# Order of the first and second layer's blocks in the two FFN stages of a macaron transformer layer

**Trace summary.** The page is one execution under the profiler, slowest core; times in us unless marked ns, Lnnn a source line. Parts: engine busy times, 40 slices in busy tenths (PEclk is TensorE's granted clock), DMA queues, the critical chain, the costliest instruction groups (busy, mean ns, idle before and its releaser), DMA issues. The chain is left out here.

```text
span 266.2 us, 7414 instructions; the slowest of 8 cores (259.8 to 266.2 us)
## 1 busy us (share of the span) xinstructions
PE 236.1 (89%) x2799; PEld 210.1 (79%) x2799; DVE 188.3 (71%) x528; ACT 155.3 (58%) x409; POOL 98.2 (37%) x260
## 2 busy tenths in 40 slices
PE   6874987889767999999999999999999998677894
PEld 6754975889646988988988989889889878465883
DVE  2566456647669598799799789799799775456353
ACT  2325382424617958948948959769679675023221
POOL 8801309100637437537447447356463000000000
PEclk9999799569856999999999999999999999999799
DMA  6999520000000000000000000000000000000001
GB/s 139 265 283 325 183 66 0 4 0 0 0 0 4 0 2 4 1 2 1 0 5 0 0 4 4 1 2 0 2 2 1 2 0 2 2 1 1 5 2 39
DMA packets 3203, 9.04 MB, mean 34 GB/s; under 512 B 480, under 2 KB 2400, under 8 KB 2784
## 3 DMA queue, kind: packets, MB, share of 16 engines
q1 hardware_dynamic: 3168, 8.58, 10.9%
HBM read 8.31 MB, written 0.26 MB: 32 GB/s over the span
## 5 line engine op out<-in xcount | busy, mean ns | idle before, releaser
L888 ACT ACTIVATE a_prob<-a_prob,a_neg_max 128x1024 f32<-128x1024 f32 (+3 forms) x64 | 52.7, 826 | 28.1 <-DVE a_neg_max L988 28.1
L988 DVE CUSTOM_DVE_ANT_0 a_prob<-a_ring,dist,a_null_min 128x512 f32<-128x512 f32 (+1 forms) x64 | 44.6, 735 | 6.7 <-PE a_ring L763 6.7
L771 PE MATMUL a_ring<-ident,a_prob 128*128 128x128 f32 x320 | 41.1, 276 | 1.6 <-DVE a_probT L974 1.6
L771 PEld LDWEIGHTS a_ring<-ident,a_prob 128*128 128x128 f32 x320 | 35.7, 141 | 5.5 <-issue 3.2
L789 PEld LDWEIGHTS a_outT<-a_probT,a_v 128*64 128x64 f32 x640 | 34.8, 137 | 2.8 <-issue 2.6
L789 PE MATMUL a_outT<-a_probT,a_v 128*64 128x128 f32 x640 | 36.9, 274 | 0.0
L881 ACT COPY a_probT<-a_ring 128x512 f32<-128x512 f32 (+1 forms) x56 | 26.3, 563 | 8.0 <-PE a_ring L771 8.0
L654 POOL TENSOR_TENSOR a_unit<-a_vectors,a_rnorm 128x512 f32<-128x512 f32 x22 | 22.4, 1044 | 21.1 <-DVEq L1046 19.9
L678 POOL TENSOR_TENSOR a_square<-a_vectors 128x512 f32<-128x512 f32 x21 | 21.9, 1041 | 18.1 <-ACT a_vectors L909 16.1
L817 PE MATMUL a_ring<-wh,a_xh 128*128 128x256 f32 (+2 forms) x72 | 25.2, 350 | 1.0 <-DVE a_xl L1074 1.0
L974 DVE COPY a_probT<-a_ring 128x512 f32<-128x512 f32 (+1 forms) x40 | 21.7, 575 | 5.9 <-PE a_ring L771 5.9
(11 more groups left out here) (170 smaller groups left out, 455.7 us busy)
## 6 DMA issues: line engine op xcount, KB each, us to landing
w<-in_W SPq DMA_DIRECT2D x2, 2048.0 KB, 14.0
w_all<-in_w_qkv SPq DMA_DIRECT2D x1, 1728.0 KB, 21.5
x<-in_x SPq DMA_DIRECT2D x2, 256.0 KB, 4.4
wo<-in_w_out SPq DMA_DIRECT2D x1, 512.0 KB, 3.7
wqT<-in_w_qT SPq DMA_DIRECT2D x1, 512.0 KB, 4.6
dist<-in_dist SPq DMA_DIRECT2D x1, 512.0 KB, 6.1
out_x<-x SPq DMA_DIRECT2D x1, 256.0 KB, 2.3
small<-in_small SPq DMA_DIRECT2D x1, 69.5 KB, 4.0
```

The lines of the kernel that those rows point to most:

```text
L771: ins = nc.tensor.transpose(bank[:, P * (j % 4):P * (j % 4) + P], prob[t][:, h, P * j:P * j + P], ident[:, :])
L888: nc.scalar.activation(p, p, ACT.Exp, bias=neg_max[a][:, t, h:h + 1], scale=-1.0, accum_out=row_sum[a][:, t, h:h + 1]).then_inc(exp_done[t ...
L988: nc.vector.tensor_tensor_reduce(out=prob[t][:, h, first:end], in0=bank[:, 0:end - first], in1=dist[:, N - wide(t) + first:N - wide(t) + e ...
```

**Timings so far.**

| | us |
|---|---|
| time, median of 3 runs (lowest to highest) | 268.27 (267.73 to 268.59) |
| the profiled execution's own time | 268.05 |
| its span, slowest core (core 7); all cores | 266.2; 259.8 to 266.2 |
| PE busy | 236.1 (89%) |
| DVE busy | 188.3 (71%) |
| ACT busy | 155.3 (58%) |
| POOL busy | 98.2 (37%) |

**Task.**

```python
def ffn(x, Wc, bc, W1, b1, W2, b2):            # 32 experts, 4 sets, expert size 32, model size 128
    grouped = x.reshape(b, s // 32, 32, 128)
    logits = einsum('bntd,des->bntes', grouped, Wc) + bc + tie
    perm = (logits == max(logits, over t))      # each expert and set takes one token of a group of 32
    permuted = einsum('bntd,bntes->bnesd', grouped, perm)
    inner = relu(einsum('bnesd,esdf->bnesf', permuted, W1) + b1)
    result = einsum('bnesf,esdf->bnesd', inner, W2) + b2
    return einsum('bnesd,bntes->bntd', result, perm)

# x: (4, 1024, 128), float32
x = x + 0.5 * ffn(layernorm(x), ...)
x = x + attention(layernorm(x), ...)            # 16 heads of 64, causal, ALiBi, 2 null keys
x = x + 0.5 * ffn(layernorm(x), ...)
```

**Modification.** In `ffn`, used by both FFN stages, `first(2)` is issued in front of `second_of(0)` instead of behind it. The other lines and the other engines' lists are as they were.

```diff
             first(0)
             first(1)
+            first(2)
             second_of(0)
-            first(2)
             second_of(1)
             first(3)
             second_of(2)
             second_of(3)
```

**Effect.** Run time went up by 0.98%.

| | before | changed |
|---|---|---|
| time, median of 12 runs each | 267.86 us (266.93 to 268.96) | 270.85 us (268.85 to 271.73) |
| ratio to before, 95% interval | | 1.0098 (1.0078 to 1.0118) |
| span of the profiled execution, slowest core | 266.2 us | 269.4 us |
| span, mean of the 8 cores | 263.3 us | 266.7 us |
| first FFN, from the first L242 record to attention's first row, mean of cores | 23.68 us | 24.80 us |

The change makes the kernel 1.0% slower (the ratio has an estimate of its own, a little under the quotient of the two medians, 1.011). Of the 3.4 us that a core loses on average, 2.5 are lost in the second FFN, 1.1 in the first, and none in attention.

A forecast was written before the change was run, and what follows sets the result against it. TensorE was taken to set the pace around the change, with the first FFN ending on other engines. Gains of 0.5 and 0.76 us, summed to 1.3 of 268.27 us, gave 267.0 us, 8 times in 10 between 265.7 and 267.9.

The forecast's parts named there:

- fits into the idle time whole: First FFN: a 0.76 us first-layer block moved into TensorE's 1.40 us idle time brings the rest of its list 0.76 us earlier.
- Nothing is added, in matmuls, copies or bytes: Both FFN stages: the reordering was taken to add no work of these kinds to the kernel.
- Back to back except where they wait for ScalarE to write hb: Around the change, TensorE's second-layer matmuls were said to pause only for hb, after the first two blocks.
- What the move gives in the second FFN: Second FFN: the 0.76 us block fills 0.80 us of idle time almost whole; all 0.76 us reach the end.
- The bonus: Less idle time ahead of second-layer records might keep the granted clock up, for up to 1.6 us per stage; only a little counted.
- The first FFN: Stage ends on the chain hb, wh, wl, then attention; VectorE's keep steps let through roughly 0.5 of 0.76 us.
- The rival: Last stage, slowest core: two more second-layer blocks at half clock, +1.6 us each, giving 270.2 us; slower overall had chance 0.07.

**Why the prediction was wrong.**

Forecast was 267.0 us, 1.3 us faster; measured were 270.85 us, 3.0 us (1.0%) slower than before.

The main cause: TensorE ran out of instructions. Its instructions come in blocks of 128 matmul records with their 128 weight loads, and in the second FFN a new block could be executed 3.0 to 3.5 us after the block before it had been begun. A block of small first-layer matmuls runs through in 1.3 us. In the kernel before, the wait for hb and up to 16 slower second-layer records stood between, and the end of the block in the second FFN fell among the last of those, about 3.7 us after the first record at full clock, when the next block was there. With the third first-layer block in front it fell inside that block, 1.4 us after the first record, and TensorE stood idle for 1.4 to 2.2 us on all eight cores. Two runs show it from both sides. With the changed order and 22 tiny matmuls ahead of the stage, which move the block's end from record 143 to record 99, the stop was gone and the second FFN took 14.18 us in place of 17.85, the whole kernel 267.74 us. With the order of before and 6 tiny matmuls, which make the block end 12 records sooner, a stop of 0.18 to 1.12 us appeared on all eight cores, and the stage took 0.7 to 1.2 us longer even on cores at full clock. The whole kernel took 270.82 us, of which a part is lower clock that had set in before that stop.

Point by point:

- **The step that failed**: that the third block, 0.76 us of work, "fits into the idle time whole, so the rest of TensorE's list comes 0.76 us earlier". It was costed by its records' durations, and the idle time was read as free for any work. The idle time was also the time in which the next instructions came, and nothing in the sum stood for them. In place of 0.76 us earlier, the second layer began 2.10 us later in the second FFN (4.22 against 2.12 us after the first record, means of cores).
- **"Nothing is added, in matmuls, copies or bytes"** was true and not enough: 16.4 KB of instructions had to come in the same order, but were wanted about 2.2 us sooner (1.4 in place of about 3.7 us after the first record).
- **"Back to back except where they wait for ScalarE to write hb"**, as the forecast had TensorE's second-layer matmuls around the change, was not so in the trace of the kernel before: on six cores they stopped on "issue" behind record 315 of the first FFN, for 0.27 us on the slowest core and up to 2.31 us on another. These stops could have been read before the change was made.
- **What the move gives in the second FFN** (0.76 us forecast) was there behind the stop, and larger. From the second layer's first record to the end a core at full clock took 13.06 us before (15.18 less 2.12) and 12.06 in the changed order (15.74 less 3.68 on core 1; 14.18 less 2.12 in the run with the block's end moved): 1.00 us.
- **The sum there**: +2.10 (stop) - 1.00 (moved block) + 1.39 (more time at the lower clock) = +2.49 us, the measured 17.85 less 15.36. The clock's part is what is left over the full-clock times: 17.85 - 4.22 - 12.06 = 1.57 after, 15.36 - 2.12 - 13.06 = 0.18 before. So of the 2.49 us the stop, less the move's gain, makes 1.10, and the clock the larger part.
- **The bonus** of a clock that stays up had the wrong sign. Less idle time was meant to keep it; the stop made more. The clock was low in this stage on seven cores, against one before: on four it fell within the stop, on two up to 0.9 us behind it, on one ahead of it. Where there was no stop, in the run with the changed order and the block's end moved, the last stage took 14.17 to 14.18 us on every core.
- **The first FFN** (0.5 us forecast) lost 1.1 us. That attention waits there for hb, then wh, then wl was right: wl ended at 49.93 us and attention began at 50.23 on core 7. But the last hb came later, behind stops after record 63 and of 1.5 to 2.4 us ahead of record 192. Stops were in the kernel before as well, behind record 63 on two cores and behind record 315 on six; the idle time on "issue" in the stage went from 1.17 to 2.52 us a core. With 92 more tiny records ahead of the stage, which move both ends, there was one stop, at record 99, and the stage took 23.34 us against 24.80.
- **The rival** named, half-clock stretches on more second-layer blocks at 270.2 us, met the size nearly, and the lower clock was a large part of the loss, 1.39 of 2.49 us in the second FFN. But it came with the stop: in the two runs of the changed order without a stop in this stage no core had the lower clock there. A pure theory of the clock does not explain core 1, which stayed at full clock in that stretch, stopped for 1.69 us and was still 0.56 us slower than before in the stage (15.74 against 15.18).

Open: what passes in the 1.2 to 1.6 us between the end of a packet and the first instruction of its block; why the clock fell ahead of the stop on one core of the changed kernel, and on five with the order of before and 6 tiny matmuls; and how the 1.1 us of the first FFN divide into stop, clock and the move's gain.

**What to carry to other kernels.**

Idle time of TensorE between bursts of very short matmuls may be the time in which its next instructions come, so before filling it, count instructions as well as microseconds: here 256 instructions, about 10 ns a matmul record, ran out in 1.3 us, and their successors could run only 3.0 to 3.5 us after the block had begun. The sign in a trace is a stop on "issue" at the same record on every core, whatever the clock, with stops 128 matmul records apart, each of them ended 1.2 to 1.6 us after the end of a packet on the instruction queue. Where such bursts can't be thinned out, the place at which the block ends can be moved by a few tiny instructions ahead, where the engine waits anyway; it moves again with every edit further up, and tiny matmuls are not free (about 33 ns a record here), so versions of a kernel should be compared stage by stage before an order is blamed.

**What the runs showed of the hardware that was not expected.**

- TensorE's instructions come in packets of 16.4 KB, one for 256 instructions. In the second FFN of the changed kernel the packet began 0.65 to 0.84 us after the block before it had begun and took 0.9 to 1.3 us; its instructions ran 1.3 to 1.5 us after its end, 3.0 to 3.5 us in all. Over 96 stops in seven kernels, TensorE went on 1.2 to 1.6 us after the end of a packet.
- In the first FFN, two stops 128 records apart ended 3.45 to 3.73 us one behind the other in the changed kernel, and in the other runs up to 3.7 us of one was idle time. In the kernel before, the packet behind the stop at record 315 began only 3.4 to 6.5 us after record 191, while the core's other queues moved 220 to 390 GB/s. In the changed kernel the packet behind record 191 began 1.9 to 3.6 us after it with no such traffic, so no run tells how much of the delay was the traffic's.
- Twelve added records on top of TensorE's 2799 changed the whole time by 1.0%, as much as the reordering did, part of it by a clock that was lower on five cores.
- On core 7 the clock fell to 1.2 GHz in an idle time of 2.1 us and came back only well into the second layer: 32 records took 6.18 us in place of 3.84.
- A record of a 32-column matmul took 10 to 12 ns in the first layer's bursts at full clock and 33 ns in the bursts of filler at the same clock. The filler writes one and the same place of PSUM each time; no run tells whether that is why.
